# Layer 1 attention: gated scores computed transposed and accumulated onto the transposed softmax in PSUM, softmax scaled on GpSimd

## The chip, the cores and the metric

The kernel is one program on one core of a Trainium2 chip. It computes four transformer layers from start to end in one launch. The metric is the device time of one execution in microseconds. The engines are named TensorE (PE in the profile, with PEld for its weight loads), VectorE (DVE), ScalarE (ACT), GpSimd (POOL) and SyncE (SP, which issues DMAs). Times within the kernel are counted from the start of the profiled span.

## The reference

The model has a batch of 8 sequences of 256 tokens with 256 channels. Each layer adds an attention and a feed-forward network, both of the same layer norm. The change is in the attention of layer 1, which is a mean of two attentions over the same q, k and v (16 heads of 128, and 4 heads of keys and values, each shared by 4 heads):

```python
qs = softmax(q, axis=-1); ks = softmax(k, axis=-1)
gl = log_sigmoid(k) / 16                       # the gate
sq, sk = apply_rotary(q), apply_rotary(k)
# gated linear attention: a state S[128, 128] per head, over the tokens t
S = S * exp(gl_t)[..., None] + ks_t[..., None] * v_t[..., None, :]
o_gla_t = einsum('bhk,bhkv->bhv', qs_t, S)
# softmax attention
attn = softmax(where(causal, einsum('bqhd,bkhd->bhqk', sq, sk) * scale, min))
o = 0.5 * attn @ v + 0.5 * o_gla               # then the output projection Wo
```

The kernel writes the gated part as a causal matrix too: `g[i, j] = (qs_i * up_i) . (ks_j * down_j)` for j <= i, where `up` and `down` are exponentials of the summed gate and its negative. So one matrix `attn + g` per head is multiplied with v.

## The kernel before

The stages follow each other: for each layer an attention and a feed-forward network, with normalizations and routing ahead. Stages are closed by a barrier of all engines. Within one, each engine has its own program order, and semaphores alone join them: an engine waits at an instruction for a count, and all that stands behind on that engine waits too.

Layer 1's attention is `attention_mixed` (L1871). It works on 32 groups n (8 sequences times 4 key heads); a group has 4 query heads and 1 key head, so there are 128 heads H. All engines run the same loop over slots, one slot for each head, with LEAD = 10 slots ahead for the group's own work. `group_at(slot, phase)` says which group is in which of 8 phases in that slot. Four slots make one group period. In the order of a period they are called here A, B, C and D: A is the slot in which TensorE computes the scores of the first head of a group (slot + 2 is a multiple of 4).

Per group, at L1986 to L2039 for TensorE:
- phases 0 and 1 (slots A, B): `project(n, t)` multiplies the 128 tokens of half t with the query weights in three parts of float32r into the one bank `pq`, which ScalarE empties by `gather_qk` (L2138). At t = 0, `gather_qk` first waits for `rotated` of the group before (L2141), and copies the keys of the group into `qk` (L2143), and then the queries (L2145).
- phases 1 and 2: VectorE takes maxima along channels (`tops`, L2219); phases 2 and 3: ScalarE exponentiates (`softmax_exps`); phase 4: VectorE takes reciprocals (`sums`) and multiplies with the gate's exponentials (`decay_qk`, L2230): two products for the key head, with the reciprocal in them, and one wide product for the four query heads, without it.
- GpSimd (L1963) rotates: two half products with sine (L1969, L1972), one whole product with cosine (L1976), a sum (L1979), which raises `rotated`. It is a plain loop over groups, each instruction as soon as its waits allow.
- phases 5 to 7: `turn(n, m)` transposes 4 blocks at a time of the rotated and decayed rows into the one bank `pt`, m = 0 to 4. ScalarE copies m = 0, 2, 4 into `tt` (L2163), VectorE m = 1 and 3 (L2272). A turn waits until the copy of the turn before has freed `pt`. Turns 1 and 2 are in C, 3 and 4 in D, 0 in B.

Per head H, in slots H - 2 to H + 2:
- `scores(H)` (L2041), slot H - 2: two products each for pS (softmax scores) and pG (gated scores), queries on rows. The first head of a group waits for all five copies of its turned blocks.
- `maxima(H)` on VectorE (L2243), slot H - 2: masks pS, takes the negative row maximum and writes the scores to `s` (L2248); then takes pG times the reciprocal times the 0/1 mask to `g` (L2255).
- `exps(H)` on ScalarE, slot H - 1; `join(H)` on VectorE (L2260), slot H - 1: reciprocal of the row sums and `s * rinv + g` (L2267).
- `turn_p(H)`, slot H: transposes the three blocks of `s` into the one bank ppT; ScalarE's `copy_p` (L2177) takes it to `pT`.
- `values(H)`, slot H + 1; ScalarE's `copy_o` (L2182), slot H + 1; `output(H)`, slot H + 2, which accumulates a group's four heads in `pout`; `add_out` on VectorE.

Once per sequence there are also keys and gates (`project_keys`, `gates` with a logarithm that needs another activation table, `decays`, `decay_exps`) in A, B, C, D of one period, and values (`project_values`) in B and C of the next; these three share the one bank `pkd`.

`mixed_weights` (L1851) lists the tables that SP loads during the normalization ahead (`tables_in`, `wo_in`). `attention_small` (L1255), the attention of layers 0 and 3, has on GpSimd a loop over 16 half sequences: a wait for row-sum reciprocals, one copy (L1359), and then four of the 64 indirect DMAs that dispatch token rows to the experts (L1361).

## Time and profile before

| what | us |
|---|---|
| median of 3 runs | 2500.55 (2498.1 to 2507.22) |
| the profiled execution | 2506.14 |
| its span, first to last instruction | 2504.3 |

Over the whole span PE is busy 1978.5 us (79%), DVE 1347.0 (54%), ACT 1255.2 (50%), POOL 728.5 (29%). A share over the whole span mixes stages with different limits, so a change in one stage is read from that stage: first the busy time of each engine within it, then who waited for whom, then the instructions in order of time over one period of the loop. In a line of the timeline a number in brackets is the time that the engine stood idle before the instruction, and what ended it. Matmuls overlap and their ends are modelled, so on PE the distance between starts says more than the durations.

### The profile page before, as it was taken

To read this page: it belongs to the slowest core of one execution; us is meant where nothing else is said; L and a number is where in the kernel's file an instruction comes from. 1 tells how busy PE (TensorE), PEld (TensorE's weight loads), DVE (VectorE), ACT (ScalarE), POOL (GpSimd) and SP (SyncE) were. 2 spreads that over 40 slices of the span, in tenths; PEclk is the share of its full clock that TensorE was granted. 3 is DMA by queue.
4 is the path that set the end of the run, shared out by engine and by line. 5 is a ranking of instruction groups with operands and counts; after the bars stand their busy time and mean duration, and the time that the engine had idled before them with its cause. 6 is when DMAs were issued, how large, how long until landed. Compare 5 with 4: busy or idle time off the path is not lost. (4 is left out here: it accounts for less than half of the span.)

```text
span 2504.3 us, 39829 instructions
## 1 busy us (share of the span) xinstructions
PE 1978.5 (79%) x11560; PEld 1547.7 (62%) x11560; DVE 1347.0 (54%) x4434; ACT 1255.2 (50%) x3970; POOL 728.5 (29%) x571
## 2 busy tenths in 40 slices
PE   3698799976489999999998996475999324997787
PEld 3366566654268877877787875365788322665665
DVE  2677422245368777877786226455333446776144
ACT  1388533321467777777775212175477210887221
POOL 0234200045344434444441001172000541333045
PEclk7799999997599999999999997597899756999788
DMA  6411133334100000000000110160255320000644
GB/s 267 177 44 49 64 95 93 93 103 148 42 1 1 1 1 1 1 1 1 1 1 16 45 51 9 73 257 28 67 160 161 99 83 0 29 6 4 210 154 130
DMA packets 96050, 173.40 MB, mean 69 GB/s; under 512 B 18074, under 2 KB 73695, under 8 KB 94192
## 3 DMA queue, kind: packets, MB, share of 16 engines
q1 hardware_dynamic: 77424, 126.99, 15.0%
q0 software_dynamic: 18432, 44.05, 5.7%
q8 instruction: 95, 1.56, 0.3%
q14 instruction: 99, 0.81, 0.1%
HBM read 112.27 MB, written 65.01 MB: 71 GB/s over the span
## 5 line engine op out<-in xcount | busy, mean ns | idle before, releaser
L1499 ACT ACTIVATE a_s<-a_s,a_nmax 128x128 f32<-128x128 f32 (+1 forms) x512 | 226.5, 446 | 41.6 <-DVE a_nmax L1556 41.2
L950 POOL DMA_INDIRECT f_yg<-y,l_slot x128 | 127.1, 993 | 382.1 <-issue 365.1
L702 DVE TENSOR_TENSOR e_hid<-e_gate,e_pG 128x128 f32<-128x128 f32 (+1 forms) x192 | 59.3, 309 | 241.8 <-ACT e_gate L677 241.8
L1556 DVE CUSTOM_DVE_ANT_0 a_s<-a_ring,all_cmask 128x128 f32<-128x128 f32 (+1 forms) x512 | 157.7, 349 | 46.2 <-PE a_ring L1415 46.2
L2267 DVE SCALAR_TENSOR_TENSOR a_s<-a_s,a_rinv,a_g 128x128 f32<-128x128 f32 (+1 forms) x256 | 168.5, 699 | 4.5
L989 ACT ACTIVATE f_gate<-f_pg 128x512 f32<-128x512 f32 x60 | 35.9, 598 | 224.9 <-PE f_pg L868 224.9
L2248 DVE CUSTOM_DVE_ANT_0 a_s<-a_pS,all_cmask 128x128 f32<-128x128 f32 (+1 forms) x256 | 81.0, 353 | 121.5 <-PE a_pS L2049 121.5
L284 POOL DMA_INDIRECT xg<-late_xn,l_slot_d x128 | 127.4, 995 | 38.2 <-issue 38.2
L591 POOL DMA_INDIRECT e_yg<-y,l_slot x64 | 60.6, 946 | 266.5 <-SPq L565 246.6
L2078 PE MATMUL a_pout<-a1w_wo,a_oT 128*128 128x256 f32 x512 | 132.0, 380 | 2.7 <-ACT a_oT L2184 2.0
L1425 PE MATMUL a_ppT<-all_ident,a_s 128*128 128x128 f32 x768 | 131.4, 283 | 1.6 <-DVE a_pT L1571 0.8
L1976 POOL TENSOR_TENSOR a_src<-a_qk,a1w_cos 128x1280 f32<-128x1280 f32 x32 | 93.1, 2910 | 125.8 <-PE a_pt L2038 125.8
L1425 PEld LDWEIGHTS a_ppT<-all_ident,a_s 128*128 128x128 f32 x768 | 88.3, 142 | 66.1 <-issue 52.8
L1969 POOL TENSOR_TENSOR a_rsin<-a_qk,a1w_sin 128x640 f32<-128x640 f32 x32 | 49.8, 1555 | 266.3 <-ACT a_qk L2145 266.3
L1051 DVE TENSOR_TENSOR f_hid<-f_gate,f_pu 128x512 f32<-128x512 f32 x60 | 41.2, 687 | 157.9 <-PE f_pu L868 119.7
L2154 ACT ACTIVATE a_e<-a_qk,a_top 128x128 f32<-128x128 f32 x320 | 123.5, 390 | 0.0
L625 PE MATMUL e_pG<-l_wres,e_xgT 128*128 (+1 forms) x448 | 120.0, 391 | 1.8 <-ACT e_xgT L670 1.8
L894 PE MATMUL f_pout<-f_w,f_hid 128*128 128x256 f32 x480 | 113.9, 390 | 8.3 <-DVE f_hid L1051 8.3
L2038 PE MATMUL a_pt<-all_ident,a_src 128*128 128x128 f32 x640 | 99.3, 279 | 26.1 <-ACT a_tt L2165 23.4
L2173 ACT ACTIVATE a_s<-a_s,a_nmax 128x128 f32<-128x128 f32 (+1 forms) x256 | 113.3, 448 | 0.1
L625 PE MATMUL e_pG<-l0e_wres,e_xgT 128*128 x320 | 110.1, 467 | 0.1
L894 PEld LDWEIGHTS f_pout<-f_w,f_hid 128*128 128x128 f32 x480 | 93.4, 195 | 23.9 <-DVE f_hid L1051 9.9
(341 smaller groups left out, 5605.9 us busy)
## 6 DMA issues: line engine op xcount, KB each, us to landing
e_xs<-xg SPq DMA_DIRECT2D x176, 128.0 KB, 2.2
y<-e_ys SPq DMA_DIRECT2D x176, 128.0 KB, 1.7
l_wres<-in_L_resident SPq DMA_DIRECT2D x3, 4224.0 KB, 25.9
xg<-blank_zeros SPq DMA_DIRECT2D x4, 3072.0 KB, 20.2
s_w<-in_L_bank SPq DMA_DIRECT2D x32, 384.0 KB, 3.9
l0e_wres<-in_L_resident SPq DMA_DIRECT2D x4, 2432.0 KB, 17.0
f_w<-in_L_bank SPq DMA_DIRECT2D x16, 448.0 KB, 3.3
f_w<-in_L_shared SPq DMA_DIRECT2D x14, 448.0 KB, 3.8
```

The source lines that it names most:

```text
L284: nc.gpsimd.indirect_dma_start(out=xg[:, :], out_offset=bass.IndirectOffsetOnAxis(ap=slot_d[:, t, j:j + 1], axis=0), in_=xn[:, t, :], in_o ...
L625: last = nc.tensor.matmul(pG[n % 2][:, 0:2 * I], xgT[n % 2][:, k, :], weights(n, k * 2 * I, (k + 1) * 2 * I), start=(k == 0), stop=(k == K ...
L894: last = nc.tensor.matmul(pout[t // 2][:, t % 2, :], hid[g][:, j * P:(j + 1) * P], w2, start=False, stop=False, skip_group_check=True)
L950: nc.gpsimd.indirect_dma_start(out=yg[i % GR][:, :], out_offset=None, in_=y, in_offset=bass.IndirectOffsetOnAxis(ap=slot[:, t, j:j + 1], a ...
L1425: last = nc.tensor.transpose(ppT[H % 2][:, i * P:(i + 1) * P], s[:, H % RING, i * P:(i + 1) * P], ident[:, :])
L1499: last = nc.scalar.activation(s[:, r, lo_:hi_], s[:, r, lo_:hi_], ACT.Exp, scale=-1.0, bias=nmax[:, r, t:t + 1], accum_out=rsum[hb % 2][:, ...
L1556: last = nc.vector.tensor_tensor_reduce(s[:, r, lo_:hi_], ring[H % QD][:, lo_:hi_], const["cmask"][:, lo_:hi_], op0=ALU.add, scale=-scale, ...
L2038: last = nc.tensor.transpose(pt[:, c * P:(c + 1) * P], src[:, kind, t, h, :], ident[:, :])
L2078: last = nc.tensor.matmul(pout[:, t, :], oT[H % 2][:, t * P:(t + 1) * P], wo[:, n % HKV * GQ + h, :], start=(h == 0 and t == 0), stop=(h = ...
L2154: last = nc.scalar.activation(e[:, t, h, :], qk[:, t, h, :], ACT.Exp, bias=top[:, at:at + 1], accum_out=total[:, at:at + 1])
L2173: last = nc.scalar.activation(s[j][:, lo:hi], s[j][:, lo:hi], ACT.Exp, scale=-1.0, bias=nmax[j][:, t:t + 1], accum_out=rsum[j][:, t:t + 1])
L2267: last = nc.vector.scalar_tensor_tensor(out=s[j][:, lo:hi], in0=s[j][:, lo:hi], scalar=rinv[j][:, t:t + 1], in1=g[H % 2][:, lo:hi], op0=AL ...
```

## The change

1. pG is gone. After the three transposes of `s`, `turn_p` adds to the same bank ppT the gated scores with keys on rows: two products of the key block (stationary) and the query blocks (moving), accumulated onto the transposed softmax.
2. The causal mask of the gated part is applied on the way out of ppT: VectorE's `keep_p` multiplies with a table `mask` (keys on rows) in place of ScalarE's `copy_p`. The table is a further load in `mixed_weights`.
3. The reciprocal of the query heads' channel softmax, which had been in L2255, goes into `decay_qk`, now ten products per group in two halves (phases 4 and 5).
4. `join` is split. VectorE keeps the reciprocal (`inverse`); the product `s * rinv` is GpSimd's (`weigh`), two instructions per head with the reciprocal column broadcast.
5. GpSimd runs the slot loop: in each slot `weigh(slot + 1)`, then the halves of the rotation in phase 2 (C), the whole in phase 3 (D), the sum in phase 4 (A).
6. The bank that pG had becomes a second `pt`; a turn waits for the copy of the turn two before. Copies m = 0 and 4 stay on ScalarE, 1, 2 and 3 are VectorE's.
7. In `attention_small` five of the 64 dispatches follow each half sequence, so that they end after the 13th of 16.

`gather_qk` and its wait for `rotated`, `values`, `output` and the projections are as before. The diff, without declarations of tiles and semaphores:

```diff
-                    for i in range(4 * hb, 4 * hb + 4):
+                    for i in range(5 * hb, min(5 * hb + 5, 4 * NT)):
                         send(i)
...
-        g = [sp.sb(f"g{i}", [P, SC]) for i in range(2)]
-        pt = sp.ps("pt", [P, 512])
+        pt = [sp.ps(f"pt{i}", [P, 512]) for i in range(2)]
-        pG = sp.ps("pG", [P, 512])
+        ON_ACT, ON_DVE = (0, 4), (1, 2, 3)
...
+                def weigh(H):
+
+                    j = H % GQ
+                    pool.wait_ge(rinv_ready, H + 1)
+                    for t, (lo, hi) in enumerate(spans):
+                        last = nc.gpsimd.tensor_tensor(s[j][:, lo:hi], s[j][:, lo:hi],
+                                                       rinv[j][:, t:t + 1].broadcast_to([P, hi - lo]), ALU.mult)
+                    last.then_inc(p_ready, 1)
+
+                for slot in SLOTS_ALL:
+                    at = [group_at(slot, phase) for phase in range(8)]
+                    if 0 <= slot + 1 < NH:
+                        weigh(slot + 1)
+                    if at[2] is not None:
+                        rotate_halves(at[2])
+                    if at[3] is not None:
+                        rotate_whole(at[3])
+                    if at[4] is not None:
+                        rotate_sum(at[4])
...
-                    if m % 2:
-                        pe.wait_ge(tt_even_read, 3 * n + (m + 1) // 2)
-                    else:
-                        after(pe, tt_even_read if m == 0 else tt_odd_read, 3 * n if m == 0 else 2 * n + m // 2)
+                    u = NTT * n + m
+                    if u > 1:
+                        turned_read(pe, u - 2)
...
-                    for kind, bank, read, done in ((0, pS, max_ready, s_done), (1, pG, g_read, g_done)):
-                        after(pe, read, H)
-                        nc.tensor.matmul(bank[:, 0:P], of[:, kind, h, 0, :], of[:, kind, GQ, 0, :], start=True, stop=True)
-                        nc.tensor.matmul(bank[:, P:SC], of[:, kind, h, 1, :], of[:, kind, GQ, :, :],
-                                         start=True, stop=True).then_inc(done, 1)
+                    after(pe, max_ready, H)
+                    nc.tensor.matmul(pS[:, 0:P], of[:, 0, h, 0, :], of[:, 0, GQ, 0, :], start=True, stop=True)
+                    nc.tensor.matmul(pS[:, P:SC], of[:, 0, h, 1, :], of[:, 0, GQ, :, :],
+                                     start=True, stop=True).then_inc(s_done, 1)
...
                     for c in range(3):
-                        last = nc.tensor.transpose(ppT[:, c * P:(c + 1) * P], s[H % GQ][:, c * P:(c + 1) * P], ident[:, :])
-                    last.then_inc(pT_done, 1)
+                        nc.tensor.matmul(ppT[:, c * P:(c + 1) * P], s[H % GQ][:, c * P:(c + 1) * P], ident[:, :],
+                                         start=(c == 0), stop=False, is_transpose=True, skip_group_check=True)
+                    nc.tensor.matmul(ppT[:, 0:SEQ], of[:, 1, GQ, 0, :], of[:, 1, h, :, :], start=False, stop=False,
+                                     skip_group_check=True)
+                    nc.tensor.matmul(ppT[:, SEQ:SC], of[:, 1, GQ, 1, :], of[:, 1, h, 1, :], start=False, stop=True,
+                                     skip_group_check=True).then_inc(pT_done, 1)
...
-                    for t in range(QT):
-                        nc.vector.scalar_tensor_tensor(out=src[:, 1, t, GQ, :], in0=e[:, t, GQ, :],
-                                                       scalar=inv[n % 2][:, t * HB + GQ:t * HB + GQ + 1],
-                                                       in1=down[b % 2][:, t, gr, :], op0=ALU.mult, op1=ALU.mult)
-                    nc.vector.tensor_tensor(src[:, 1, :, 0:GQ, :], e[:, :, 0:GQ, :],
-                                            up[b % 2][:, :, gr, :].unsqueeze(2).broadcast_to([P, QT, GQ, EH]),
-                                            ALU.mult).then_inc(decayed, 1)
+                    for h in range(HB):
+                        at = t * HB + h
+                        of = (up if h < GQ else down)[b % 2]
+                        last = nc.vector.scalar_tensor_tensor(out=src[:, 1, t, h, :], in0=e[:, t, h, :],
+                                                              scalar=inv[n % 2][:, at:at + 1], in1=of[:, t, gr, :],
+                                                              op0=ALU.mult, op1=ALU.mult)
...
+                def keep_p(H):
+
+                    dve.wait_ge(pT_done, H + 1)
+                    after(dve, oT_done, H - 1)
+                    nc.vector.tensor_tensor(pT[H % 2][:, :], ppT[:, 0:SC], wts["mask"][:, :, :].rearrange("p a c -> p (a c)"),
+                                            ALU.mult).then_inc(pT_read, 1)
...
                     if 0 <= slot + 1 < NH:
-                        join(slot + 1)
+                        inverse(slot + 1)
+                    if 0 <= slot < NH:
+                        keep_p(slot)
+                    if at[6] is not None:
+                        copy_turned(at[6], 2)
...
                     if at[4] is not None:
                         sums(at[4])
-                        decay_qk(at[4])
+                    for t in range(QT):
+                        if at[4 + t] is not None:
+                            decay_qk(at[4 + t], t)
```

## Rows read from the trace of the kernel before

**Rows 1.** Busy us (instructions) of PE, PEld, DVE, ACT, POOL; PEclk, DMA share, GB/s.
```profile
695.00:1368.00 673.00, 620.95 (x3610) 535.02 (x3608) 507.90 (x1430) 487.09 (x1643) 268.57 (x121) 1.00 0.00 1
```

**Rows 2.** Waits from 720 to 1340 us: us in total, times, longest us.
```profile
PE a_pS L2048 <- ACT a_tt L2165: 22.7, 29, 1.1
PE a_pt L2038 <- ACT a_tt L2165: 22.1, 14, 1.7
...
ACT a_qk L2143 <- POOL a_src L1979: 9.6, 21, 0.5
```

**Rows 3.** Timeline of TensorE over one plain group: start us, us, what, idle before.
```profile
1034.92 0.49 PE L2048 MATMUL a_pS<-a_tt 128*128 128x128 f32 x2 [0.69 <-ACT a_tt L2165]
...
1036.15 0.58 PE L1993 MATMUL a_pq<-a1w_wqh,l_xh 128*128 128x512 f32 x1
...
1038.59 0.49 PE L2056 MATMUL a_ppT<-all_ident,a_s 128*128 128x128 f32 x3
...
1039.57 0.39 PE L2048 MATMUL a_pS<-a_tt 128*128 128x128 f32 x2
...
1040.23 0.38 PE L2048 MATMUL a_pG<-a_tt 128*128 128x128 f32 x2
...
1043.14 0.49 PE L2056 MATMUL a_ppT<-all_ident,a_s 128*128 128x128 f32 x3
...
1044.56 0.39 PE L2048 MATMUL a_pS<-a_tt 128*128 128x128 f32 x2
...
1053.48 0.49 PE L2048 MATMUL a_pS<-a_tt 128*128 128x128 f32 x2 [0.69 <-ACT a_tt L2165]
```

**Rows 4.** Timeline of GpSimd in layer 3's attention, the shortest idle time there.
```profile
2293.10 0.40 POOL L1359 COPY a_rwide<-a_rinv 128x256 f32<-128x256 f32 x1 [3.77 <-DVE a_rinv L1564]
```

**Rows 5.** Timeline of TensorE in a group with the key projection (K).
```profile
1069.04 0.66 PE L2038 MATMUL a_pt<-all_ident,a_src 128*128 128x128 f32 x4 [1.68 <-ACT a_tt L2165]
...
1075.62 0.66 PE L2038 MATMUL a_pt<-all_ident,a_src 128*128 128x128 f32 x4 [1.47 <-ACT a_tt L2165]
...
1080.52 0.49 PE L2048 MATMUL a_pS<-a_tt 128*128 128x128 f32 x2 [1.09 <-ACT a_tt L2165]
```

**Rows 6.** Timeline of VectorE in slots C and D of the plain group.
```profile
1045.42 0.29 DVE L2248 CUSTOM_DVE_ANT_0 a_s<-a_pS,all_cmask 128x128 f32<-128x128 f32 x1 [1.61 <-PE a_pS L2049]
...
1046.07 0.74 DVE L2255 SCALAR_TENSOR_TENSOR a_g<-a_pG,a_inv,all_cmask 128x128 f32<-128x128 f32 x2
1046.73 0.68 DVE L2274 COPY a_tt<-a_pt 128x512 f32<-128x512 f32 x1
1047.33 0.15 DVE L2263 RECIPROCAL a_rinv<-a_rsum 128x2 f32<-128x2 f32 x1
...
1048.18 0.81 DVE L2223 TENSOR_REDUCE a_top<-a_qk 128x5 f32<-128x640 f32 x1
...
1051.55 3.45 DVE L2267 SCALAR_TENSOR_TENSOR a_s<-a_s,a_rinv,a_g 128x128 f32<-128x128 f32 x2
```

**Rows 7.** Timeline of GpSimd in the same stretch.
```profile
1043.15 1.54 POOL L1969 TENSOR_TENSOR a_rsin<-a_qk,a1w_sin 128x640 f32<-128x640 f32 x1 [6.99 <-ACT a_qk L2145]
...
1048.84 2.91 POOL L1976 TENSOR_TENSOR a_src<-a_qk,a1w_cos 128x1280 f32<-128x1280 f32 x1 [2.64 <-PE a_pt L2038]
1051.83 2.89 POOL L1979 TENSOR_TENSOR a_src<-a_src,a_rsin 128x1280 f32<-128x1280 f32 x1
```

**Rows 8.** Timelines of ScalarE (two rows) and TensorE (one) in the run-in.
```profile
683.11 0.42 ACT L2143 ACTIVATE a_qk<-a_keys 128x256 f32<-128x256 f32 x1 [3.40 <-POOL a_src L1979]
683.44 0.58 ACT L2145 ACTIVATE a_qk<-a_pq 128x512 f32<-128x512 f32 x1
...
684.07 0.79 PE L1993 MATMUL a_pq<-a1w_wqh,l_xh 128*128 128x512 f32 x1 [5.62 <-ACT a_qk L2145]
```

**Rows 9.** Groups of VectorE by line and shape, 690 to 1365: busy us, mean ns, idle before.
```profile
L2255 DVE SCALAR_TENSOR_TENSOR a_g<-a_pG,a_inv,all_cmask 128x256 f32<-128x256 f32 x128 | 60.6, 474 | 0.0
...
L2236 DVE SCALAR_TENSOR_TENSOR a_src<-a_e,a_inv,a_down 128x128 f32<-128x128 f32 x62 | 19.0, 348 | 1.1
```

More of the change, by code:

```diff
@@ L1851, in mixed_weights @@
 def mixed_weights(kept, raw, w):
-    shapes = {"cos": [P, QT, EH], "sin": [P, QT, EH], "decay": [P, QT, P], "wo": [P, HQ, D]}
+    shapes = {"cos": [P, QT, EH], "sin": [P, QT, EH], "decay": [P, QT, P], "mask": [P, 3, P], "wo": [P, HQ, D]}
     tiles = {n: kept.sb(n, shape) for n, shape in shapes.items()}
@@ L1965, in _, with rotate_halves @@
                 half = [P, QT, HB, EH // 2]
-                pool.wait_ge(wts["tables_in"], 16 * 3)
-                for n in range(NG):
+                pool.wait_ge(wts["tables_in"], 16 * 4)
+                def rotate_halves(n):
                     pool.wait_ge(q_read, QT * (n + 1))
@@ L2175, in exps @@
                     last.then_inc(exp_ready, 1)
-                def copy_p(H):
-                    act.wait_ge(pT_done, H + 1)
-                    after(act, oT_done, H - 1)
-                    nc.scalar.activation(pT[H % 2][:, :], ppT[:, 0:SC], ACT.Copy).then_inc(pT_read, 1)
                 def copy_o(H):
@@ L2199, in _ @@
                             (gates if phase < 2 else decay_exps)(b, phase % 2)
-                    if 0 <= slot < NH:
-                        copy_p(slot)
                     for phase in range(5, 7):
@@ L2209, in _ @@
                         copy_o(slot - 1)
-                    if at[6] is not None:
-                        copy_turned(at[6], 2)
                     if at[7] is not None:
@@ L2251, in maxima, with inverse @@
                     last.then_inc(max_ready, 1)
-                    dve.wait_ge(g_done, H + 1)
-                    after(dve, p_ready, H - 1)
-                    for t, (lo, hi) in enumerate(spans):
-                        last = nc.vector.scalar_tensor_tensor(out=g[H % 2][:, lo:hi], in0=pG[:, lo:hi],
-                                                              scalar=inv[n % 2][:, t * HB + j:t * HB + j + 1],
-                                                              in1=const["cmask01"][:, lo:hi], op0=ALU.mult, op1=ALU.mult)
-                    last.then_inc(g_read, 1)
-                def join(H):
+                def inverse(H):
                     j = H % GQ
@@ L2366, in program @@
                     raw = Space(nc, first, "n1x")
-                    wts, w_loads, splits = mixed_weights(kept, raw, {k: a["L1_" + k] for k in
-                                                                     ("wq", "wk", "wv", "wo", "cos", "sin", "decay")})
+                    w1 = {k: a["L1_" + k] for k in ("wq", "wk", "wv", "wo", "cos", "sin", "decay")}
+                    w1["mask"] = a["cmask01T"].rearrange("p (a c) -> p a c", a=3)
+                    wts, w_loads, splits = mixed_weights(kept, raw, w1)
                     xn = raw.sb("xn", [P, NT, D])
```

47 lines of the change are left out of this document (26 added, 21 removed).

## The prediction

> **What bounds the kernel now.** I read first the busy time by stretch [rows 1]. Layer 1's attention heads run from 695 to 1368 us, 673 us, and TensorE is busy 621 us of them at granted clock 1.00; VectorE has 508, ScalarE 487, GpSimd 269. So TensorE's program order sets the pace, and only two things can move the time: TensorE's instructions and its waits. Next the waits [rows 2]: two kinds carry them. Scores of a new group wait for ScalarE's last copy of the turned blocks (29 times, 22.7 us), and turns wait for ScalarE to free the single bank `pt` (14 times, 22.1 us). Last the timeline of one plain group [rows 3]. I call its four slots A (new group's scores), B, C, D. They begin at 1034.92, 1039.57, 1044.56 and, 8.92 us after C, the next A at 1053.48: a period of 18.56 us. Eight batches of four groups follow each other: one group (K) also projects keys and decays, the next (V) values, two are plain.
>
> **What is on no path.** The transposed gated scores use the same stationary and moving shapes as pG did (128 and 256 columns), four matmuls per head before and after; they move from `scores` to `turn_p`, so TensorE's sum is 0 either way. VectorE loses both L2255 and both L2267 per head and gains one masked copy per head, one copy_turned per group and eight small products in place of one wide one; ScalarE loses copy_p and one copy_turned per group. Both have at least a quarter of the stretch idle [rows 1], so this is worth nothing by itself. The mask's load is one more small DMA on SP's queue ahead of `wo`, during the normalization; SP issues nothing after it that is waited for early, and the mask's first reader is the first masked copy, behind the whole run-in: 0. The dispatch of layers 0 and 3 sends five rows per half batch in place of four: GpSimd was idle 3.77 us ahead of its next copy even where these stand closest [rows 4], a fifth send would have to be longer than that to delay it, and nothing waits for the sends before the attention is over: 0, bounds -1 and +1.
>
> **What is gained.** The second `pt` bank removes the waits of L2038 on ScalarE, all in K (1.68 and 1.47 each [rows 5], 7 times). They don't vanish whole. ScalarE there is behind with the gates, and its copy_o comes after the copy_turned that TensorE waited for; TensorE now runs on to `output`, which needs that copy_o, and I put 1.1 and 0.5 us there; K's third wait of 1.09 falls to 0.9. That is 4.24 - 2.5 = 1.7 us per K. The wait of 0.69 at A in every other group stays: the copy of turn 4 is on ScalarE still, and scores follow at once. The first group's five turns no longer share one bank whose copies take 0.68 [rows 6]: about 2 us, once.
>
> **What is added: GpSimd's order.** GpSimd now runs, slot by slot, `weigh(slot+1)` and then a third of the rotation: halves in C, whole in D, sum in A. Before, it ran ahead of the slots as soon as its inputs came: its sum ran from 1051.83 to 1054.72, 1.24 us into A [rows 7]. Behind that sum is queued a wait which the change leaves as it is: `gather_qk` of the next group (L2141, slot A on ScalarE) waits for `rotated`. Already before, ScalarE stood there now and then (21 times, 9.6 us [rows 2]), and in the run-in, where the sum was late, one sees all of the chain [rows 8]: ScalarE idle 3.40 on the sum, the two copies at 683.11 and 683.44, TensorE going on at 684.07 after 5.62 idle, 0.96 after the sum. TensorE's second projection (slot B) can't start before, since `pq` is one bank.
>
> The new chain inside A: scores of head A+2 to the maxima, 0.86 (1044.56 to 1045.42); maxima 0.65 (to 1046.07) [rows 3, 6]; reciprocal 0.2; so rinv(A+1) comes at A+1.7. `weigh`: GpSimd's two-input products took 1.54 for 640 elements and 2.91 for 1280 [rows 7], 2.14 ns an element and 0.17 fixed, so 0.44 + 0.72 = 1.15 for 128 and 256. Sum 2.9. Gather to TensorE 0.96. Total A+6.7. TensorE would reach that projection at A+5.31: A lasts 4.65, and pS takes 0.66 in B (1039.57 to 1040.23) [rows 3]. The floor of the stall is 1.4 us, even if GpSimd is idle when A begins.
>
> It often isn't. From rinv(C+1), at x after C, GpSimd has three weighs, halves (3.07), whole (2.95), sum (2.9): 12.4, with some 0.4 of semaphores 12.8, and 1.0 to TensorE. The deadline is 8.92 + 5.31 = 14.2 after C, so the stall is about x - 0.4. x: when TensorE goes on in B at R, turn_p starts at R + 2.44 (1036.15 to 1038.59) and C at R + 2.44 + 1.42 + 0.66 (1043.14 to 1044.56, plus the moved scores). turn_p is through 1.2 after its start, 0.9 ahead of C; then VectorE has the masked copy 0.57 (between 0.47 for 256 and 0.68 for 512 elements out of PSUM), tops 0.81, five decay products 1.5 (0.31 each, 19.0 us for 62) [rows 6, 9], so the maxima of C+2 start at C+1.9 in place of C+0.86, and x = 1.9 + 0.65 + 0.6 (copy_turned) + 0.2 = 3.3 at most; I take 3.0. The stall after a plain group is then 2.3 to 2.9; I take 2.3. V's longer B and C leave VectorE on time, K's late ScalarE delays weigh(C+1) but TensorE is late as well; both are followed by the floor, 1.45.
>
> **Port.** VectorE's product of two SBUF tensors took 3.45 for the pair at 1051.55, and it ended when GpSimd's sum did [rows 6, 7]; L2255, with one operand in PSUM, has a mean of 474 ns for 256 elements [rows 9]. The ten decay products have two SBUF operands, so five of them will stand behind the sum in A. I count nothing: what they delay (maxima of B+2) is waiting for ScalarE then. The Trainium skill states the same as a rule ("SBUF — State Buffer", Who interferes with whom: a VectorE instruction with two SBUF inputs contends with a GpSimd instruction that reads SBUF, and the loser blocks for the whole instruction); the pair above agrees. A rule that speaks against the change: the Trainium skill's "GPSIMD Engine Reference", 4.1 Engine selection, gives elementwise products to VectorE, GpSimd being about twice as slow with two inputs. By the rows 7 and 9 it is 2.1 against about 1 ns an element, which agrees; by that rule the scaling was better left on VectorE, and the sum above would lose 0.6 us a head from its chain.
>
> **Sum.** Projections stall in 29 groups. 7 are K: +0.8 (2.3 less the key projection's extra 1.4 us in A) - 1.7 = -0.9 each, -6. 7 V and 7 that follow V: 1.45 each, +20. 7 that follow a plain group and one at the end: 2.3 each, +18. Run-in -2. Total +30 us, on the profiled execution 2506.1 (span 2504.3) to 2536. That execution lies 5.6 above the median of the runs shown, 2500.55; I add the 30 to the median: **2530**.
>
> **Rivals.**
> - Cheap scaling: the column operand costs nothing and GpSimd scales at the price of its one-input copy, 0.40 for 256 elements [rows 4], 0.27 estimated for 128. Each weigh is 0.5 shorter: 22 stalls of 0.95, K -1.4, run-in -2: +9, 2510. Against: rotation's table operands, also broadcast, show no such discount [rows 7].
> - Dear scaling: a weigh of 2.3 us (twice my price, by a slow broadcast or by hand-overs of the port with the decay products). Three of them lie in the chain: 22 stalls of 4.5 and K +2.5, some +115: 2615. For it: nothing shows a GpSimd instruction this small. Longer idle stretches may also cost clock: after 5.62 us idle the first projection matmul took 0.79 where it takes 0.58 in the plain group [rows 3, 8], whereas K's waits of 1.68 are in a stretch at clock 1.00 [rows 1, 5].
> - Not slower: the sum ends in time. Its place is slot A on GpSimd; it decides at A+4.35 (5.31 - 0.96). If rotations run ahead far enough that `rotated` comes before that, no projection stalls, and L2038's waits go whole: -22 [rows 2] and -2, 2477. For it: GpSimd has over half the stretch idle. Against: the sum is queued behind weigh(A+1), which needs maxima that start at A+0.86.
> - That the slots change nothing (rotation still running ahead, `weigh` slipping between) is this same case, with the same time.
>
> **How the numbers follow.** Forecast (2515 to 2551) 0.62; cheap scaling 0.14; dear 0.12; not slower 0.12, of which a quarter ends near no change. About 0.5% (12.5 us) is what a measurement of this kernel can tell from no change. Faster by more 0.09; within 0.17 (cheap scaling and that quarter); slower 0.74. Range 2504 to 2580: the forecast, cheap scaling and the milder half of dear.
>
> **What would show it.** Right: L1993 on TensorE idle 1.4 to 2.5 us on ScalarE's a_qk about 29 times; ScalarE's L2143 waiting 4 to 6 us for GpSimd's sum; no TensorE wait on `pt`; plain groups of 20 to 21 us; two scaling instructions of 0.44 and 0.72 us. Wrong: `rotated` before A+4.35, or weigh far from 1.15, or TensorE waiting for p_ready or VectorE's masked copy in place of a_qk.

## The result, and the profile after

| | us | against before |
|---|---|---|
| before, median of 20 executions | 2499.35 | |
| after, median of 20 | 2509.16 (2498.18 to 2516.35) | ratio 1.0034, 95% interval 1.0021 to 1.0048 |
| forecast | 2530 (2504 to 2580) | 1.0118 |

So the change costs 5 to 12 us, some 9, where 30 were forecast: slower, but by less than 0.5%. The profiled execution of after took 2514.01 us, its span 2512.2, against 2504.3 before, +7.9. Laid side by side, instruction by instruction, the two traces give that difference in four places: layer 1's attention +16.3, the ends of the attentions of layers 0 and 3 -5.4 and -4.4, and +1.4 in other stages (3.0 lost in layer 0's shared experts, 1.6 won in layer 3's), which differ so between other pairs of runs below too.

Layer 1's attention from its first scores on, of after [rows 1 for before]; columns: stretch, its length, busy us of PE, PEld, DVE, ACT, POOL, granted clock, DMA share, GB/s:

```profile
690.00:1382.00 692.00, 629.30 (x3608) 533.07 (x3608) 383.66 (x1294) 417.63 (x1486) 389.09 (x378) 1.00 0.00 1
```

VectorE lost 124 us of work and ScalarE 69, GpSimd gained 121, and TensorE ran the same instructions (3608 records, 3610 before). So the stage is longer by waits, and by what a wait costs beyond its idle time: in the group below TensorE idles for 1.18, and the group is 1.45 longer than before. The waits of after between 720 and 1350 us (us in total, times, longest; [rows 2] for before):

```profile
POOL a_s L1997 <- DVE a_rinv L2284: 268.9, 79, 7.3
...
ACT a_qk L2178 <- POOL a_src L1989: 136.3, 28, 4.9
...
PE a_pq L2023 <- ACT a_qk L2180: 25.5, 22, 1.2
```

The waits for the bank `pt` are gone from TensorE. New is the second projection's wait for ScalarE's gather, 22 times, and behind it ScalarE's wait for GpSimd's sum has grown from 9.6 us to 136.3. One plain group of after on TensorE, from its first scores (slot A) over those of slot B to the second projection ([rows 3] for before; start us, us, what, idle before):

```profile
1037.01 0.49 PE L2076 MATMUL a_pS<-a_tt 128*128 128x128 f32 x2 [0.69 <-ACT a_tt L2201]
...
1037.58 0.58 PE L2023 MATMUL a_pq<-a1w_wqh,l_xh 128*128 128x512 f32 x1
...
1041.66 0.39 PE L2076 MATMUL a_pS<-a_tt 128*128 128x128 f32 x2
...
1043.66 0.50 PE L2023 MATMUL a_pq<-a1w_wqh,l_xh 128*128 128x512 f32 x1 [1.18 <-ACT a_qk L2180]
```

And what led to it, on GpSimd from the slot C before (which began at 1028.09) to A, and on ScalarE:

```profile
1031.10 0.97 POOL L1997 TENSOR_TENSOR a_s<-a_s,a_rinv 128x128 f32<-128x128 f32 x2 [5.11 <-DVE a_rinv L2284]
1032.03 1.55 POOL L1975 TENSOR_TENSOR a_rsin<-a_qk,a1w_sin 128x640 f32<-128x640 f32 x1
1033.54 1.55 POOL L1978 TENSOR_TENSOR a_rsin<-a_qk,a1w_sin 128x640 f32<-128x640 f32 x1
1035.05 0.97 POOL L1997 TENSOR_TENSOR a_s<-a_s,a_rinv 128x128 f32<-128x128 f32 x2
1035.98 2.91 POOL L1984 TENSOR_TENSOR a_src<-a_qk,a1w_cos 128x1280 f32<-128x1280 f32 x1
1038.85 0.97 POOL L1997 TENSOR_TENSOR a_s<-a_s,a_rinv 128x128 f32<-128x128 f32 x2
1039.78 2.89 POOL L1989 TENSOR_TENSOR a_src<-a_src,a_rsin 128x1280 f32<-128x1280 f32 x1
```

```profile
1042.70 0.42 ACT L2178 ACTIVATE a_qk<-a_keys 128x256 f32<-128x256 f32 x1 [4.87 <-POOL a_src L1989]
1043.03 0.58 ACT L2180 ACTIVATE a_qk<-a_pq 128x512 f32<-128x512 f32 x1
```

GpSimd waits once, for the reciprocal in C, and then seven entries (an entry `x2` is one scaling) stand back to back for 11.6 us. ScalarE waits 4.87 us for the last of them, the gather takes 0.96, and TensorE has stood idle for 1.18.

That group follows a plain one. Elsewhere GpSimd waits again behind C: in V the last such wait is for the reciprocal in A, and in the plain group behind V for the one in D (one row each):

```profile
996.05 0.97 POOL L1997 TENSOR_TENSOR a_s<-a_s,a_rinv 128x128 f32<-128x128 f32 x2 [1.30 <-DVE a_rinv L2284]
...
1015.04 0.97 POOL L1997 TENSOR_TENSOR a_s<-a_s,a_rinv 128x128 f32<-128x128 f32 x2 [2.08 <-DVE a_rinv L2284]
```

So the chain that ends in TensorE's wait has one scaling in it in V, two in the group behind V and three in the group above. The three chains end almost equally late: TensorE's idle time is 1.10, 1.19 and 1.18.

In K the waits of [rows 5] look like this (timeline of TensorE, the wait of 0.69 at the next A left in):

```profile
984.09 1.13 PE L2113 MATMUL a_pout<-a1w_wo,a_oT 128*128 128x256 f32 x4 [1.14 <-ACT a_oT L2215]
...
989.54 1.13 PE L2113 MATMUL a_pout<-a1w_wo,a_oT 128*128 128x256 f32 x4 [0.29 <-ACT a_oT L2215]
...
994.29 0.49 PE L2076 MATMUL a_pS<-a_tt 128*128 128x128 f32 x2 [0.69 <-ACT a_tt L2201]
```

The end of layer 0's attention, TensorE, GpSimd and the DMA queue of SP, first before, then after (GpSimd's row is its last instruction in the stage: a dispatch before, a copy after):

```profile
280.66 1.10 PE L1459 MATMUL a_pj<-l_awo,a_oT 128*128 128x256 f32 x4 [0.61 <-DVE all_x L1588]
290.28 1.34 PE L618 MATMUL e_pX<-all_ident,e_xs 128*128 128x128 f32 x4 [8.52 <-DMA e_xs<-xg]
...
280.20 0.98 POOL L284 DMA_INDIRECT xg<-l_xn,l_slot_d  x1 [0.30 <-issue]
...
287.27 7.91 SPq L576 DMA_DIRECT2D e_xs<-xg  x7
```

```profile
280.48 1.10 PE L1459 MATMUL a_pj<-l_awo,a_oT 128*128 128x256 f32 x4 [0.60 <-DVE all_x L1588]
285.69 0.47 PE L618 MATMUL e_pX<-all_ident,e_xs 128*128 128x128 f32 x2 [4.12 <-DMA e_xs<-xg]
...
275.43 0.40 POOL L1359 COPY a_rwide<-a_rinv 128x256 f32<-128x256 f32 x1 [9.51 <-DVE a_rinv L1564]
...
282.86 7.26 SPq L576 DMA_DIRECT2D e_xs<-xg  x7
```

Before, the last dispatch was over on GpSimd at 281.18, half a microsecond ahead of the attention's last matmuls (281.76), and the first load of dispatched rows started at 287.27, 6.1 us later. It did not wait for those rows. The semaphore that counts their landing, for which this load waits in the program, had its last count at 282.62, and between 283 and 287 us no DMA moved anything (before; columns as in the first view of this section):

```profile
283.00:287.00 4.00, 0.00 (x0) 0.00 (x0) 0.00 (x0) 0.00 (x0) 0.00 (x0) 0.87 0.00 0
```

What came late is the barrier that closes the stage. GpSimd enters it with an instruction called DRAIN, shown here first before, then after (times, ns shortest/median/longest, first and last start in us):

```profile
L1344 POOLq DRAIN  x1: 8513/8513/8513, 278.0 to 278.0; - x1
```

```profile
L1344 POOLq DRAIN  x1: 5738/5738/5738, 275.4 to 275.4; - x1
```

Before, it ended at 286.5, 5.3 us behind the last dispatch, when the other engines had been through since 282.3 (VectorE's drain). After, it ended at 281.2, 5.3 us behind the copy at 275.43, although the last dispatched rows had landed at 252.2; VectorE's drain, at 282.1, was now the last, and the load started 1.3 us behind the last matmuls. Layer 3 is alike: before, GpSimd's drain ended at 2313.86, 5.3 us behind the last dispatch, and SP's first load there, at 2314.63, reads nothing that was dispatched.

### The profile page after: what moved, and what is told of

The parts are those of the page before. It is cut to its first block and busy times, and to the rows that moved or that the text cites. A ratio compares the mean times of both kernels' runs of the same rounds, so it can differ in the third digit from the quotient of the medians.

```text
span 2512.2 us, 39574 instructions
## 1 busy us (share of the span) xinstructions
PE 1982.5 (79%) x11558; PEld 1544.0 (61%) x11560; DVE 1224.5 (49%) x4306; ACT 1184.1 (47%) x3810; POOL 847.7 (34%) x827
## 5 line engine op out<-in xcount | busy, mean ns | idle before, releaser
L1997 POOL TENSOR_TENSOR a_s<-a_s,a_rinv 128x128 f32<-128x128 f32 (+1 forms) x256 | 124.4, 507 | 293.8 <-DVE a_rinv L2284 293.8
L2290 DVE TENSOR_TENSOR a_pT<-a_ppT,a1w_mask 128x384 f32<-128x384 f32 x128 | 71.3, 557 | 193.3 <-PE a_ppT L2091 193.3
L2113 PEld LDWEIGHTS a_pout<-a1w_wo,a_oT 128*128 128x128 f32 x512 | 91.0, 189 | 29.9 <-ACT a_oT L2215 18.8
L683 ACT ACTIVATE e_ys<-e_pY 128x256 f32<-128x256 f32 x176 | 67.4, 383 | 77.6 <-PE e_pY L635 77.6
```

Source lines behind the costliest of these rows:

```text
L1997: last = nc.gpsimd.tensor_tensor(s[j][:, lo:hi], s[j][:, lo:hi], rinv[j][:, t:t + 1].broadcast_to([P, hi - lo]), ALU.mult)
L2113: last = nc.tensor.matmul(pout[:, t, :], oT[H % 2][:, t * P:(t + 1) * P], wo[:, n % HKV * GQ + h, :], start=(h == 0 and t == 0), stop=(h = ...
```

## The experiments

Every time below is a median of several executions; the ratio is against the kernel before on the same chip, with its 95% interval. The periods of the groups, from the first scores of one to those of the next, in the middle of the stage (us; P1 is the plain group behind V, P2 the one behind P1; the same batch in every run, the fourth of the seven that begin with a K):

| run | K | V | P1 | P2 | batch |
|---|---|---|---|---|---|
| before | 27.01 | 21.31 | 18.56 | 18.55 | 85.43 |
| after | 25.17 | 22.71 | 20.01 | 20.00 | 87.90 |
| sends | 27.00 | 21.32 | 18.53 | 18.55 | 85.40 |
| attn | 25.18 | 22.71 | 20.00 | 20.02 | 87.91 |
| early | 25.02 | 21.32 | 18.54 | 18.55 | 83.43 |
| swap | 25.02 | 21.34 | 19.22 | 19.20 | 84.77 |
| weigh2 | 29.41 | 23.79 | 21.86 | 24.37 | 99.43 |
| dve_scale | 25.53 | 21.33 | 18.56 | 19.09 | 84.51 |
| one_bank | 25.10 | 23.08 | 20.27 | 20.28 | 88.73 |
| act2 | 25.41 | 22.69 | 19.93 | 19.99 | 88.03 |
| both | 25.98 | 22.96 | 20.17 | 20.18 | 89.28 |
| early_first | 24.05 | 20.37 | 17.58 | 17.58 | 79.58 |
| before_first | 26.21 | 20.36 | 18.13 | 18.12 | 82.82 |

From the second of these batches on the rows repeat within 0.1 us, with two exceptions: dve_scale's K was 24.98 in one batch, and weigh2's batches lie between 99.2 and 102.8.

### The dispatch alone: sends, and the change without it: attn

The kernel before with one line changed (sends); the change with that line put back (attn).

```diff
-                    for i in range(4 * hb, 4 * hb + 4):
+                    for i in range(5 * hb, min(5 * hb + 5, 4 * NT)):
```

> The kernel before with one edit: five dispatches per half sequence in place of four, in layers 0 and 3. The prediction priced this at 0 (-1 to +1), so 2500. What the traces of before and after suggest instead: the experts' first load of rows waits for the last dispatch, which was issued after the attention's last matmuls; TensorE resumes 5.4 us earlier in layer 0 and 4.4 us earlier in layer 3, and 3 us of it are lost again by the end of layer 0's shared experts. That theory expects 7 to 10 us less than before (ratio 0.996 to 0.997).

> The change without that edit (four dispatches, as before); all of the attention part stays. If the two parts add up, layer 1 alone costs what lies between its first and last instruction in the two traces: +16 us against before (ratio 1.0065), 7 to 10 us more than the whole change. If the parts interact (the dispatch gain not being worth anything by itself), it is the same as the change, 1.0034.

Measured: sends 2491.26 us, ratio 0.9963 (0.995 to 0.9975), 8.6 less than before; attn 2520.83, ratio 1.0082 (1.0067 to 1.0096), 20.9 more. They add up to the whole change within their intervals (-8.6 + 20.9 = 12.3, against 5 to 12). Two changes of opposite sign were measured as one. In the trace of sends the gains sit where those of after do, 4.7 us at the end of layer 0's attention and 4.0 in layer 3's, and the groups of layer 1 keep their periods (table). The gain depends on nothing else in the change. Its size was expected, but the theory on record has the wrong waiter: the last dispatch was issued ahead of the last matmuls, and its rows had landed before the load. In this trace GpSimd's drain in layer 0 begins at 274.1, takes 5.74 and ends at 279.8, ahead of the attention's end.

### The wait that nothing needs: early

`gather_qk` waits until the cosine product, the last reader of `qk`, is done. GpSimd's own wait guards the sine products' scratch tile.

```diff
                 def rotate_halves(n):
                     pool.wait_ge(q_read, QT * (n + 1))
+                    after(pool, rotated, n)
...
-                        after(act, rotated, n)
+                        after(act, pool_chain, 3 * n)
```

> The whole change, and the wait of the next group's gather released after the product that last reads the gathered tile, not after the sum behind it (the sum's own scratch tile is guarded by a wait of GpSimd on its own sum of four slots earlier, long done). Theory: the stall of TensorE's second projection (1.1 to 1.2 us idle, 1.45 us of period, 22 groups) is a wait for the sum that nothing needs; it goes, plain groups fall from 20.0 to 18.55 us and V's from 22.7 to 21.3, and the time from about 2509 to 2477 (ratio to before 0.991). Rival: the longer period comes from elsewhere (the added matmuls on top of the turned softmax, the port shared by GpSimd and VectorE, or the scores' own wait); then periods stay near 20 us and the time within 10 us of the change.

Measured: 2473.15 us, ratio 0.989 (0.9874 to 0.9906), 36 less than the change and 27 less than before. The periods fall as the theory said, to 18.54, 18.55 and 21.32. ScalarE's gather and GpSimd in a P2 group of this run, which began at 1021.70:

```profile
1023.63 0.42 ACT L2179 ACTIVATE a_qk<-a_keys 128x256 f32<-128x256 f32 x1 [1.11 <-POOL a_src L1985]
```

```profile
1020.67 2.93 POOL L1985 TENSOR_TENSOR a_src<-a_qk,a1w_cos 128x1280 f32<-128x1280 f32 x1
1023.54 0.98 POOL L1998 TENSOR_TENSOR a_s<-a_s,a_rinv 128x128 f32<-128x128 f32 x2
1024.47 2.91 POOL L1990 TENSOR_TENSOR a_src<-a_src,a_rsin 128x1280 f32<-128x1280 f32 x1
```

GpSimd's queue is as before this edit and its sum still ends 5.7 us into A, at 1027.38; but the gather runs from 1023.63, beside the scaling, and TensorE no longer waits. The whole of the stall was one wait on a later event than the tile needs.

### The order on GpSimd: swap

```diff
                     at = [group_at(slot, phase) for phase in range(8)]
+                    if at[4] is not None:
+                        rotate_sum(at[4])
                     if 0 <= slot + 1 < NH:
                         weigh(slot + 1)
...
-                    if at[4] is not None:
-                        rotate_sum(at[4])
```

> The whole change with GpSimd's order inside a slot turned: the rotation's sum ahead of the scaling. Theory A (GpSimd's instructions stand one behind the other from slot C on, and the product ahead of the sum ends 1.9 us into A): the sum starts at A+1.9 in place of A+2.8, the stall falls from 1.45 to 0.5, 22 groups, about 21 us less than the change (2488). Theory B, that of the prediction (the sum waits for the reciprocal by way of the scaling, GpSimd being free): the sum would start when A does, and the stall goes whole, 32 us less (2477). If the scaling then comes too late for its transposes, TensorE shows a wait for it in slot B instead.

Measured: 2480.21 us, ratio 0.9924 (0.9904 to 0.9945), 29 less than the change. In the plain groups theory A holds: 19.2 us, 0.66 of the 1.45 left. GpSimd shows why, in a P2 group whose A began at 1019.77:

```profile
1018.74 2.92 POOL L1984 TENSOR_TENSOR a_src<-a_qk,a1w_cos 128x1280 f32<-128x1280 f32 x1
1021.74 2.89 POOL L1989 TENSOR_TENSOR a_src<-a_src,a_rsin 128x1280 f32<-128x1280 f32 x1
1024.59 1.02 POOL L1997 TENSOR_TENSOR a_s<-a_s,a_rinv 128x128 f32<-128x128 f32 x2
```

The product ahead of the sum ends 1.9 us into A, so the sum can't start with A though it waits for no reciprocal now. In V theory B holds: 21.34, no stall. Behind K, whose slots are longer, GpSimd is through with the product 0.45 us into V's A (976.76 + 2.91, A at 979.22), and there the reciprocal alone had held the sum back. TensorE waited for the scaling once, 0.9 us.

### Dearer scaling: weigh2

```diff
                 def weigh(H):
                     j = H % GQ
                     pool.wait_ge(rinv_ready, H + 1)
+                    after(pool, spare_done, 2 * H)
+                    for t, (lo, hi) in enumerate(spans):
+                        nc.gpsimd.tensor_tensor(spare[:, lo:hi], s[j][:, lo:hi],
+                                                rinv[j][:, t:t + 1].broadcast_to([P, hi - lo]),
+                                                ALU.mult).then_inc(spare_done, 1)
                     for t, (lo, hi) in enumerate(spans):
```

> The whole change with each scaling on GpSimd done twice, first into a spare tile that nobody reads: some 0.9 us more per head on GpSimd, nothing else. Theory A (from slot C to A GpSimd's instructions stand back to back, three scalings among them, so each one's price counts three times): plain groups get 2.7 us longer (14), V and K groups 0 to 2.2 (14), so +45 to +62 against the change, 2554 to 2571. Theory B (only the scaling between the reciprocal of slot A and the sum is on the chain): 0.9 us in 22 groups, +20, 2529.

Measured: 2609.21 us, ratio 1.0427 (1.041 to 1.0445), 100 more than the change: above both theories. The stall in P2 and, for comparison, in the P1 ahead of it (timeline of TensorE, P1 first):

```profile
1072.44 0.50 PE L2029 MATMUL a_pq<-a1w_wqh,l_xh 128*128 128x512 f32 x1 [3.04 <-ACT a_qk L2186]
...
1095.22 0.79 PE L2029 MATMUL a_pq<-a1w_wqh,l_xh 128*128 128x512 f32 x1 [3.97 <-ACT a_qk L2186]
```

In P2 the idle time grew from 1.18 to 3.97: 2.79, three times the 0.93 by which GpSimd's next entry follows a scaling. Theory A's mechanism is right there: each scaling between C's reciprocal and the sum counts. In P1 it grew by 1.85, two of them, and in V from 1.10 to 2.19, little more than one, as GpSimd's waits for the reciprocals of D and of A let expect. Over the stage TensorE's waits at the second projection grew from 26.3 us to 89.0, by 63, which is the top of theory A's range. What theory A lacked is the clock. The stretch of P2 and the whole stage by windows (busy us of PE, PEld, DVE, ACT, POOL, granted clock, DMA share, GB/s):

```profile
1095.20:1099.00 3.80, 3.78 (x10) 3.06 (x11) 0.94 (x6) 1.70 (x6) 1.90 (x4) 0.55 0.02 4
1099.00:1103.00 4.00, 4.00 (x29) 3.65 (x28) 2.66 (x8) 1.85 (x6) 0.00 (x0) 1.00 0.00 0
690.00:1484.00 794.00, 665.52 (x3608) 558.98 (x3608) 441.95 (x1294) 418.46 (x1484) 507.61 (x634) 0.95 0.00 1
```

For 3.8 us behind that wait TensorE had about the lower of its two levels (1.2 in place of 2.4 GHz): six projection matmuls took 2.72 from the first start to the output's, in place of 1.50 in the change (1043.66 to 1045.16), and the output matmuls 1.22 in place of 0.86. That is 1.58 more, which with the 2.79 makes the 4.37 by which the group is longer. Over the stage a granted clock of 0.95 in place of 1.00 is an estimated 40 us (0.05 of 794), which with the 63 accounts for the 100.

The length of a wait alone does not decide. The clock fell at P2's waits of 4.0 us in every batch, at P1's of 3.04 in four of seven (the one shown is not among them), at K's of 2.6 in four of six and at V's of 2.2 in five of seven. So these runs show that such waits can cost clock, not from which length on.

### The scaling on VectorE: dve_scale

```diff
                     nc.vector.reciprocal(rinv[j][:, :], rsum[j][:, :]).then_inc(rinv_ready, 1)
+                    dve.wait_ge(rinv_ready, H + 1)
+                    for t, (lo, hi) in enumerate(spans):
+                        last = nc.vector.tensor_scalar(s[j][:, lo:hi], s[j][:, lo:hi], rinv[j][:, t:t + 1], None,
+                                                       op0=ALU.mult)
+                    last.then_inc(p_ready, 1)
```

`weigh` is taken out of GpSimd's loop.

> The whole change with the softmax scaled on VectorE, right behind the reciprocal, as two products with a per-row scalar; GpSimd has the rotations alone and runs ahead, as before the change. Theory: without scalings in its queue the sum is early again, the stall goes, plain groups take 18.55 us, and the time is that of the run with the early release, 2473 (2468 to 2480). Rival: the longer period was VectorE's new work and its port as much as GpSimd's queue; then VectorE, with 0.4 to 0.7 us more per head, delays the maxima or the masked copy, TensorE waits for these, and the time stays above 2490.

Measured: 2489.01 us, ratio 0.9952 (0.9937 to 0.9968), 20 less than the change, 16 more than early. V and P1 are as the theory said. P2 and K are 0.5 us longer than in early, and two of the first slots together 6.5 us longer than in the change, where TensorE waits 2.09 and 2.36 for VectorE. In P2 it is the port, so the rival has a part (VectorE, GpSimd and TensorE in a P2 group):

```profile
1021.98 3.28 DVE L2285 TENSOR_SCALAR a_s<-a_s,a_rinv 128x128 f32<-128x128 f32 x2
...
1026.99 0.55 DVE L2285 TENSOR_SCALAR a_s<-a_s,a_rinv 128x128 f32<-128x128 f32 x2
...
1022.20 2.90 POOL L1989 TENSOR_TENSOR a_src<-a_src,a_rsin 128x1280 f32<-128x1280 f32 x1
...
1026.47 1.10 PE L2111 MATMUL a_pout<-a1w_wo,a_oT 128*128 128x256 f32 x4 [0.32 <-DVE all_x L2306]
```

The pair of products took 0.55 us with GpSimd idle, and 3.28 while GpSimd summed: its second product waited until the sum was through. That delayed VectorE's add of the output, and TensorE waited for it. The Trainium skill's "SBUF — State Buffer", Who interferes with whom, counts this form, a tensor by a scalar, among those that can take VectorE's second port and lock GpSimd out or be locked out. The rows agree (3.28 against 0.55). The prediction's remark that the scaling was better left on VectorE thus holds against the change as it was made, by 20 us; with the early release GpSimd's scaling is the faster, by 16.

### Where K's gain comes from: one_bank, act2 and both

```diff
-                    if u > 1:
-                        turned_read(pe, u - 2)
+                    if u > 0:
+                        turned_read(pe, u - 1)
```

is one_bank. In act2 the third turn's copy is on ScalarE again, behind `copy_o`:

```diff
-        ON_ACT, ON_DVE = (0, 4), (1, 2, 3)
+        ON_ACT, ON_DVE = (0, 2, 4), (1, 3)
```

and both has the two edits.

> The whole change, but the turns wait as if there were one bank: each for the copy of the turn just ahead, not of the one two back. Theory: what K groups (1.84 us each) and the run-in gained came from the second bank; K periods go back to about 27 us and the run-in loses its 2.6 us, so 13 to 18 us more than the change, 2522 to 2527. Rival: it came from the gated scores that no longer stand ahead of the maxima, or from the third turn's copy being on VectorE now; then the time stays at 2509.

> The whole change (two banks), but the copy of the third turn is on ScalarE again, behind its copy of the attention output, as in the kernel before. The run with one bank's waits kept K's gain of 1.8 us, so the second bank is not where it comes from. Theory: it comes from this copy, which ScalarE, late with the gates in K, did late; then K's second half goes from 12.6 back to between 13.5 and 14.6 us, 7 times, and the time rises by 6 to 14 us, 2515 to 2523. Rival: two banks and the move each do it alone (or the gated scores' going did); then K stays at 25.2 us and the time at 2509 (2505 to 2513).

> The last two edits together: waits as for one bank, and the third turn's copy on ScalarE, so that the turned blocks are handled as in the kernel before; the rest of the change stays. Each edit alone left K at 25.1 to 25.4 us. Theory A: K's gain has a third source, the copy of the turned softmax that ScalarE no longer makes (1.9 us in the K group at 967 to 997 us of before, four of 0.48); then K stays at 25.0 to 25.9 us, and the time is that of one bank, 2520 (2515 to 2526). Theory B: either bank or move is needed; then K goes back to 26.5 to 27.0 us, 7 times, 2528 to 2535.

Measured: one_bank 2520.04 (ratio 1.0071, 1.0057 to 1.0085), act2 2508.76 (1.0029, 1.0012 to 1.0046), both 2526.6 (1.0097, 1.0072 to 1.0122). One_bank costs 11 us, but not where I put them: K stays at 25.10, and every other group gets 0.26 to 0.37 longer, since a turn in D now waits for VectorE's copy. In K one turn waits 1.30 for ScalarE again, but the 1.14 that `output` waited for the same engine is gone: one wait has taken the other's place. The run-in loses 2.1 (the run-in is the time from the stage's first matmul to the first scores of the second group: 56.66 us, against 54.51 in the change and 59.37 before). Act2 changes nothing that can be measured. With both, K's waits for `pt` are back, but at 1.30 and 1.09 instead of the 1.68 and 1.47 of [rows 5]:

```profile
986.04 0.66 PE L2067 MATMUL a_pt<-all_ident,a_src 128*128 128x128 f32 x4 [1.30 <-ACT a_tt L2201]
...
992.25 0.65 PE L2067 MATMUL a_pt<-all_ident,a_src 128*128 128x128 f32 x4 [1.09 <-ACT a_tt L2201]
```

K is at 25.98, and the time lies between the ranges of the two theories. So 1.03 of its gain of 1.84 needs neither the bank nor the move. What then is left of the change for ScalarE is the copy of the turned softmax, which it no longer makes, 1.9 us in a K group; that this is the 1.03 is argued, not shown (the gated scores' going was not undone). The other 0.81 is had by the bank or by the move, either of which does most of it.

### TensorE's first wait in a group: early_first and before_first

Early with this edit, and the kernel before with it:

```diff
+                    if at[0] is not None:
+                        project(at[0], 0)
                     if 0 <= slot + 2 < NH:
                         scores(slot + 2)
-                    for phase in range(2):
-                        if at[phase] is not None:
-                            project(at[phase], phase)
+                    if at[1] is not None:
+                        project(at[1], 1)
```

> The run with the early release, and in slot A TensorE's first projection put ahead of the new group's scores, so that the 0.69 us in which the scores wait for ScalarE's last copy of turned blocks (29 times, 20.6 us with the early release) is covered by the projection's 1.4 us. Theory: nothing else is late in A, 29 x 0.69 = 20 us less than 2473, 2453. Rival: the scores, and so maxima, exponentials and scaling of head A+2, come 0.7 us later and the masked copy or the scaling is waited for in slot B or C; then 2465 to 2475.

> The kernel before with one edit: in slot A TensorE's first projection ahead of the new group's scores (the edit that took 31 us from the run with the early release). It separates what that edit is worth by itself. Theory: the wait of the scores for ScalarE's copy (29 times, 22.7 us in the trace of before) is covered here too, with some 0.28 us a group more for matmuls that no longer start after a pause: 20 to 30 us less, 2470 to 2480. Rival: the gated scores and the sum of the rotations, which ended 1.2 us into A, or the single bank's waits (22.1 us) take what is gained: above 2485.

Measured: early_first 2441.65 us, ratio 0.9765 (0.9749 to 0.978), 59 less than before and the fastest of all; 31 less than early, where 20 were expected. TensorE at the start of a group:

```profile
998.39 0.48 PE L2024 MATMUL a_pq<-a1w_wqh,l_xh 128*128 128x512 f32 x1
998.71 0.40 PE L2024 MATMUL a_pq<-a1w_wql,l_xh 128*128 128x512 f32 x1
...
999.85 0.38 PE L2077 MATMUL a_pS<-a_tt 128*128 128x128 f32 x2
1000.07 0.60 PE L2078 MATMUL a_pS<-a_tt 128*128 128x256 f32 x2
```

The wait of 0.69 is covered, and the plain group is shorter by 0.97. The remainder lies in the starts: from the scores' first product to the second it is now 0.22 us in place of 0.33 (1037.01 to 1037.34 in the change), and from the projection's first to its second 0.32 in place of 0.42. Before_first took 2488.89, ratio 0.9946 (0.9927 to 0.9965), 10 less than before: the rival. The groups give what was expected (batch -2.6), but the run-in loses 4.5, K still waits 22.0 us for `pt`, and the output matmuls now wait 7.0 us for VectorE's add. The edit is worth three times as much with the change and the early release in place.

## Why the prediction was wrong

The direction was right, and so was the wait that makes layer 1 slower: TensorE's second projection behind ScalarE's gather, behind GpSimd's sum. The size was not: 30 in place of some 9. One term, the dispatch, was put at nothing, and one chain, GpSimd's from C to the sum, was priced too dear. Term by term, for layer 1 from the two traces (us):

| term | forecast | measured |
|---|---|---|
| 7 K | 7 x -0.9 = -6 | one -0.8, six -1.83: -11.8 |
| 7 V and the 7 behind them | 14 x 1.45 = +20 | 7 x 1.39 + 7 x 1.47 = +20.0 |
| 8 behind a plain group | 8 x 2.3 = +18 | 8 x 1.47 = +11.8 |
| run-in | -2 | -4.9 |
| end | 0 | +1.3 |
| layer 1 | +30 | +16.4 |
| dispatch of layers 0 and 3 | 0 (-1 to +1) | -8.6 (sends) |

Of the 14 us by which layer 1 came out below the forecast, 12 stand in the rows of K and of the groups behind a plain one. Both are mainly the price of the same chain on GpSimd.

- **The floor of the stall was right, in V.** There GpSimd does wait for the reciprocal in A, and the chain to A+6.7 came out at A+6.57 (1000.86 - 994.29). In the group behind V the price of 1.45 held too, but not for the reason given: there the sum waits for GpSimd's queue from D on, which ends as late by chance. Swap shows it, where the plain groups keep 0.66 of the stall without that reciprocal. Early shows that the wait on `rotated` was the whole cause.
- **"I take 2.3", behind a plain group, was mis-sized.** x was right, 2.9 (the reciprocal ends at 1031.02, 2.93 behind C), though 3.0 gives 2.6 by the prediction's own sum, and the 2.3 has no reason with it. GpSimd's 12.8 was wrong: it took 11.65 (1031.02 to 1042.67). A scaling costs 0.93 in the queue and not 1.15, three times, and the 0.4 for semaphores doesn't exist here, because the instructions stand back to back. So the stall there is as short as the floor's. Weigh2 confirms the form of the sum: what a scaling costs counts three times. The means of the scaling's two instructions (last columns: busy us, mean ns, idle before):

```profile
L1997 POOL TENSOR_TENSOR a_s<-a_s,a_rinv 128x256 f32<-128x256 f32 x116 | 71.2, 614 | 0.0
L1997 POOL TENSOR_TENSOR a_s<-a_s,a_rinv 128x128 f32<-128x128 f32 x116 | 46.3, 400 | 268.9 <-DVE a_rinv L2284 268.9
```

  My 0.72 and 0.44 (1.15 together) came from [rows 7] at 2.14 ns an element; these two give 1.67. The rival of cheap scaling named the right term with too low a price, 0.67 in place of 0.93. That its 2510 is what was measured is luck: it has layer 1 at +9 in place of +16.4, and the dispatch, which it puts at 0, made up the difference.
- **K: the gain of 1.7 was near (1.84), the 0.8 charged on top of it wrong, and the cause too.** K has no stall at its second projection: the chain that was priced too dear ends there within the 1.4 us that the key projection adds to A. Of the three waits that I left there (1.1, 0.5, 0.9) the trace shows 1.14, 0.29 and 0.69. But the second bank, to which I gave the gain, is not needed for it: one_bank keeps it.
- **Run-in -2, as the bank's.** One_bank gives 2.1 of it back, so that term was right. The other 2.7 I had not seen, and no run here tells its cause. Sends, which leaves layer 1 as before, has a run-in of 58.51 against 59.37, so differences below 1 us say little.
- **"Nothing waits for the sends before the attention is over: 0" is the step that failed most.** The sentence is true and asks the wrong question. What waits is the barrier at the attention's end: GpSimd's drain ended 5.3 us behind its last instruction, so a dispatch that ended 0.6 us ahead of the last matmuls held all engines until 286.5. I had read that GpSimd's fifth send fits into its idle time, and not looked where the last send stood against the end of the stage. The rows of 280 to 290 us in the trace of before had it: TensorE idle 8.52, put down to the load behind the barrier. Why the drain takes 5.3 us stays open.
- **The port.** Five decay products stood behind the sum as said, and were slower beside it (VectorE, before the sum and beside it):

```profile
1028.40 1.13 DVE L2265 SCALAR_TENSOR_TENSOR a_src<-a_e,a_inv,a_up 128x128 f32<-128x128 f32 x4
...
1041.92 1.69 DVE L2265 SCALAR_TENSOR_TENSOR a_src<-a_e,a_inv,a_up 128x128 f32<-128x128 f32 x4
```

  It cost nothing: early has the same products beside the sum (1.71) and plain groups as short as before.

## What to carry to other kernels

When an engine's free-running work is put into an order by slots, look at who waits for its last instruction, and whether that wait names the event that it needs or a later one: here one such wait cost 36 us, and its repair was one line. A chain through an in-order queue counts every instruction between its two ends, so count how often a new one stands there before pricing it. And look at what an engine still does close to the end of a stage that a barrier closes: here GpSimd's last instruction held the barrier for 5.3 us more, whatever it was, and moving it forward was worth 8.6 us in two layers.

## What the runs showed of the hardware that I had not expected

- GpSimd multiplied 128 x 128 by a column in 400 ns and 128 x 256 in 614, 1.67 ns an element; its rotations took 1554 for 640 elements and 2913 for 1280, 2.1. The Trainium skill's "GPSIMD Engine Reference", 3.1 Elementwise — side-by-side cycle accounting, gives about 2.6 cycles an element for two inputs, at 1.2 GHz an estimated 2.2 ns: right for the rotations here, too dear for the scaling.
- GpSimd's drain at the end of a stage ended 5.29 to 5.32 us behind its last instruction wherever it had issued indirect DMAs in that stage, in all traces of this case, also where these had landed long before (layer 0 of after: 252.2, and the drain's end 281.2). Where it had issued none, it was 0.07. Whether it holds the other stages' barriers as it held these two was not tried.
- TensorE's granted clock fell at some waits of 2.2 to 4.0 us in weigh2's layer 1 and not at others of the same length, in a stage that is at 1.00 in the change; the one shown cost 1.6 us beyond its idle time.
- A product by a per-row scalar on VectorE, 0.55 us for the pair, took 3.28 beside a GpSimd sum.
